# GpSimd's products in pieces, and seven of the first image's state-times-C products on GpSimd in a four-layer convolution and scan kernel

## The chip, the cores and the metric

The kernel runs on the 8 NeuronCores of one Trainium2 chip. The batch of 16 images is split over the cores, two images to a core, and the cores share nothing but the memory of the chip. The metric is the device time of the slowest core, in microseconds (us). Before the change it is 501.27 us in the median of three runs (498.68 to 501.77).

## The reference, cut to what matters

Four layers are applied to x of shape (16, 96, 32, 32), each as `x = x + layer(group_norm(x))`: an elementwise likelihood model, a long convolution by FFT, a selective state-space scan, and a 5x5 convolution whose filter is computed for every pixel. The change touches the last two:

```python
# layer 3, the scan: 192 channels d, 16 states n, 1024 pixels t in order
def step(h, inp):
    u_t, d_t, B_t, C_t = inp
    dA = jnp.exp(d_t[..., None] * A)
    h = dA * h + (d_t * u_t)[..., None] * B_t[:, None, :]
    y_t = jnp.einsum('bdn,bn->bd', h, C_t)
    return (h, y_t)

# layer 4, the 5x5 taps: 25 products of shifted pixels and filters, summed
f = jnp.einsum('bcij,cf->bijf', sx, filt_w).reshape(b, ho, wo, K, K, HEADS)
out = jnp.einsum('bhgklij,bijklh->bhgij', patches, f)
```

All of it is float32.

## The kernel before, in words

`setup` and `stage_a` do the first two layers. `stage_c` does the rest, and only it is touched. It goes through three turns of 24 steps `q` each. Turn 0 scans the first image, and beside that prepares the scan of the second. Turn 1 scans the second image, and beside that starts the tail of the first (its output product, its norm, its filters and its taps). Turn 2 finishes the tail of the first image and does that of the second.

The 192 channels with 16 states each make 24 tiles of 128 partitions (8 channels x 16 states) by 1024 pixels. One step handles one tile:

- SyncE loads the tile `du` (delta times u, each channel's row repeated over 16 partitions) from a scratch in the chip's memory into one of nine buffers `hs` (`load_du`, L1415), four steps ahead. A buffer is free again when the round of three tiles that used it has been summed (`s_y`).
- GpSimd multiplies it by B in place (`inflow`, L1337 to L1342).
- TensorE repeats the rows of delta into a PSUM tile `pd[q % 2]` (L1685), and ScalarE turns it into the decay with an exponential (L1829).
- VectorE runs the recurrence over the 1024 pixels (`scan_tile`, L2013). It writes the state over the decay in PSUM, or, for the tiles that `POOL_HC` names, into the `hs` buffer in SBUF, as GpSimd cannot read PSUM (`state`, L1344).
- The state is multiplied by C into the `hs` buffer (`times_c`, L1355 to L1358): by VectorE in the same step, or by GpSimd two steps later, after it has done the `inflow` of that step (L1903 to L1905). For the tiles that `POOL_HC` names, the PSUM tile is free as soon as the scan has ended, else only when the product has (`wait_rows_free`, L1348).
- TensorE sums three tiles over the states into `ysum` (`ysum`, L1562), at steps 4, 7, 10 and so on, and for the last round at step 1 of the next turn.

Beside this VectorE does the elementwise work of `log1p`, `step_times_u` and `lower` (L2035 to L2060), which makes delta and du of the next half of the channels or of the next image. After `lower` of the second image (turn 0, `q == 22`), SyncE stacks the rows of delta and loads the first `du` of that image (L1462, L1454).

Each of the 25 taps of an image is a product of 128 x 768 (`tap_product`, L1298) into one of seven buffers, added up by TensorE (`add_tap`, L1657). For the first image GpSimd does the 15 taps of `POOL_TAPS`: nine of them in steps 13 to 22 of turn 1, one at step 23, each behind that step's `inflow`, and five at steps 0, 3, 3, 5 and 7 of turn 2. VectorE does the other ten. The 25 taps of the second image are VectorE's. TensorE adds a tap one step after its product is due, in its own order, ahead of that step's `ysum`.

Every engine runs its instructions in the order written, and all waits are semaphore counts. GpSimd does `times_c` of tiles 4, 13 and 19 of the first image, and of 4, 9 and 19 of the second.

Of the kernel before, what the change touches and what calls it, by code (L numbers as in the profile page):

```python
# [26 lines left out]
ALU = mybir.AluOpType  # L27
# [3 lines left out]
BATCH, C, H, W = 16, 96, 32, 32  # L31
B = BATCH // CORES
L = H * W
# [42 lines left out]
HEADS = 8  # L76
TAPS = K5 * K5
# [3 lines left out]
SB = H // RB  # L81
# [971 lines left out]

POOL_HC = [(4, 13, 19), (4, 9, 19)]


TAP_ORDER = [(di, dj) for dj in (2, 1, 3, 0, 4) for di in range(K5)]
# [9 lines left out]
NP = 7  # L1069
# [60 lines left out]
def stage_c(nc, env, I, D, out):  # L1130

    with ExitStack() as ctx:
        early, late = Arena(env["early"]), Arena(env["late"])

        def sem(name):
            return ctx.enter_context(nc.semaphore(name))
# [18 lines left out]
        u, gate1, bst, cst = [], [], [], []  # L1155
# [13 lines left out]
        xs = late.take([128, K5, SH, C])  # L1169
        fs = late.take([128, SB, TAPS * HEADS])  # L1170
        tapped = [late.take([128, SB * C]) for i in range(NP)]
# [37 lines left out]
        s_dbu = Signal(sem("dbu_done"), NSCAN)  # L1209
        s_h = Signal(sem("scan_done"), NSCAN)  # L1210
        s_hc = [Signal(sem("hc_done_dve")), Signal(sem("hc_done_pool"))]
# [6 lines left out]
        s_mul = [Signal(sem("tap_product_dve")), Signal(sem("tap_product_pool"))]  # L1218
# [17 lines left out]
        def wait(eng, signal, turn, n):  # L1236

            value = signal.at(turn, n)
            if value > 0:
                eng.wait_ge(signal.sem, value)  # L1240
# [19 lines left out]
        def shared(eng, signal, pools, img, q):  # L1260

            mine = q in pools[img]
            eng.wait_ge(signal[mine].sem, sum((n in pools[e]) == mine for e in range(img + 1) for n in range(q + 1 if e == img else NSCAN)))
# [5 lines left out]
        def on_pool(d, n):  # L1269

            return n in POOL_TAPS[d]
# [23 lines left out]
                e, m = divmod(m, TAPS)  # L1295
                eng.wait_ge(s_add.sem, tap_count(e, m if summed(e, m) else m + 1, summed))

        def tap_product(engine, d, n):  # L1298

            di, dj = TAP_ORDER[n]  # L1300
            k = di * K5 + dj
            return engine.tensor_tensor(  # L1302
                tapped[(d * TAPS + n) % NP][:].rearrange("p (s h g) -> p s h g", s=SB, h=HEADS),
                xs[:, dj, di:di + SB, :].rearrange("p s (h g) -> p s h g", h=HEADS),
                fs[:, :, k * HEADS:(k + 1) * HEADS].unsqueeze(3).broadcast_to([128, SB, HEADS, C // HEADS]), ALU.mult)

        def steps_at(steps, q):

# [2 lines left out]
        def taps_of(d, on):  # L1311

            return [n for n in range(TAPS) if TAPS_AT[d][n] == on]
# [9 lines left out]
        def wait_operands(eng, d, n):  # L1323

            wait(eng, s_fs, d, 4)
            dj = TAP_ORDER[n][1]
            if dj == HALO:
                wait(eng, s_xs, d, 3)
            else:
                wait(eng, s_shift[dj], d, s_shift[dj].per)  # L1330
            wait_tap_free(eng, d, n)

        def tile(img, q):

            return hs[(img * NSCAN + q) % RING]

        def inflow(eng, engine, b, par, q):  # L1337

            turn, slot = divmod(b * NSCAN + q, RING)
            wait(eng, s_bc, b, s_bc.per)  # L1340
            eng.wait_ge(s_du[slot], 16 * (turn + 1))
            engine.tensor_tensor(tile(b, q)[:], tile(b, q)[:], bst[par][:], ALU.mult).then_inc(s_dbu.sem, 1)  # L1342

        def state(img, q):  # L1344

            return tile(img, q) if q in POOL_HC[img] else pd[q % 2]

        def wait_rows_free(eng, img, q):  # L1348

            if q in POOL_HC[img]:  # L1350
                wait(eng, s_h, img, q + 1)
            else:
                shared(eng, s_hc, POOL_HC, img, q)

        def times_c(eng, engine, img, par, q, k):  # L1355

            wait(eng, s_h, img, q + 1)
            engine.tensor_tensor(tile(img, q)[:], state(img, q)[:], cst[par][:], ALU.mult).then_inc(s_hc[k].sem, 1)  # L1358

        def sums_out(eng, copy, d, k):  # L1360

# [5 lines left out]
        def turns(eng, turn):  # L1367

            use = BankUse(True, True, False, [0] * SPARE, spare, join=True)
            turn(0, use, front=True, scan=True)  # L1370
            for b in range(1, B):
                use = BankUse(b < B - 1, True, True, use.after(), spare)
                turn(b, use, front=b < B - 1, scan=True, tail=True)

            use = BankUse(False, False, True, use.after(), [pd[0][:, 0:HALF], pd[0][:, HALF:L]])
            turn(B, use, tail=True)
# [108 lines left out]
        def _(t):  # L1485
# [76 lines left out]
            def ysum(b, r):  # L1562

                for i in range(3):
                    shared(t, s_hc, POOL_HC, b, 3 * r + i)
                for h in range(2):
# [322 lines left out]
        @block.gpsimd  # L1889
        def _(p):  # L1890
            nc.gpsimd.memset(eps[:], EPS).then_inc(ready, 1)
            nc.gpsimd.memset(seq_dt[:, 0:KCONV - 1], 0.0).then_inc(ready, 1)
            nc.gpsimd.memset(ones[:], 1.0).then_inc(ready, 1)
            for w in range(2):

                nc.gpsimd.memset(env["prod"][1][w][:, :, :, NF:FPAD], 0.0).then_inc(s_pad, 1)
            p.wait_ge(ready, 3)

            def turn(b, use, front=False, scan=False, tail=False):
                par = b % 2  # L1900
                for q in range(NSCAN):
                    if scan:
                        inflow(p, nc.gpsimd, b, par, q)  # L1903
                        if q - 2 in POOL_HC[b]:
                            times_c(p, nc.gpsimd, b, par, q - 2, 1)  # L1905
                    for d, step in ((b - 2, NSCAN + q), (b - 1, q)):
                        for n in taps_of(d, step) if tail and d >= 0 else []:
                            if on_pool(d, n):
                                wait_operands(p, d, n)
                                tap_product(nc.gpsimd, d, n).then_inc(s_mul[1].sem, 1)  # L1910


            turns(p, turn)

        @block.vector
        def _(v):
# [86 lines left out]
            def turn(b, use, front=False, scan=False, tail=False):  # L2003
# [58 lines left out]
                def tap(d, n):  # L2062

                    if not on_pool(d, n):
                        wait_operands(v, d, n)
                        tap_product(nc.vector, d, n).then_inc(s_mul[0].sem, 1)
                    if paired(d, n):
                        wait_product(v, d, n - 1)
                        wait_product(v, d, n)
                        a, z = tapped[(d * TAPS + n - 1) % NP], tapped[(d * TAPS + n) % NP]  # L2070
                        nc.vector.tensor_tensor(z[:], z[:], a[:], ALU.add).then_inc(s_pair.sem, 1)  # L2071

                for q in range(NSCAN):
# [12 lines left out]
                    if q < HLAG and tail:  # L2086
                        times_c(v, nc.vector, d, 1 - par, NSCAN + q - HLAG, 0)
                    if q >= HLAG and scan and q - HLAG not in POOL_HC[b]:
                        times_c(v, nc.vector, b, par, q - HLAG, 0)
# [261 lines left out]
```

## Time and profile before

| | |
|---|---|
| median of 3 runs | 501.27 us (498.68 to 501.77) |
| the profiled execution's own time | 502.18 us |
| its span, first to last instruction, slowest core | 500.4 us (cores: 491.5 to 500.4) |
| VectorE (DVE) busy | 391.7 us, 78%, 464 instructions |
| TensorE (PE) busy | 369.6 us, 74% |
| ScalarE (ACT) busy | 214.7 us, 43% |
| GpSimd (POOL) busy | 161.9 us, 32%, 97 instructions |
| first two layers, until 212.3 us | DVE busy 138.0 us, POOL 20.3 us |
| tail of the second image, from 443.3 us | DVE busy 36.9 us, POOL 0.2 us |

"Busy" is time in which an engine has an instruction under way. The 1.8 us between span and time lie outside the first and last instruction. Three stretches matter here: 212.3 to 327.3 us, which is turn 0; 327.3 to 384.9 us, steps 0 to 12 of turn 1; and 384.9 to 443.3 us, the rest of turn 1. What follows is turn 2.

### The profile page before, as it was taken

To read this page: it belongs to the slowest core of one execution; us is meant where nothing else is said; L and a number is where in the kernel's file an instruction comes from. 1 tells how busy PE (TensorE), PEld (TensorE's weight loads), DVE (VectorE), ACT (ScalarE), POOL (GpSimd) and SP (SyncE) were. 2 spreads that over 40 slices of the span, in tenths; PEclk is the share of its full clock that TensorE was granted. 3 is DMA by queue.
4 is the path that set the end of the run, shared out by engine and by line. 5 is a ranking of instruction groups with operands and counts; after the bars stand their busy time and mean duration, and the time that the engine had idled before them with its cause. 6 is when DMAs were issued, how large, how long until landed. Compare 5 with 4: busy or idle time off the path is not lost.

```text
span 500.4 us, 4212 instructions; the slowest of 8 cores (491.5 to 500.4 us)
## 1 busy us (share of the span) xinstructions
PE 369.6 (74%) x1354; PEld 160.3 (32%) x1354; DVE 391.7 (78%) x464; ACT 214.7 (43%) x281; POOL 161.9 (32%) x97
## 2 busy tenths in 40 slices
PE   1418999878795986676498862769557979868976
PEld 1107533223232421222133211213135435325543
DVE  3766676869876405779998999779999999954994
ACT  3253688956311426155825882265842122301000
POOL 0460000000100000073656656083845893940000
PEclk9855899979977597686879976658757898989999
DMA  4770050400000003693278581592576960000700
GB/s 83 160 164 3 0 137 22 114 2 0 0 0 3 1 0 83 158 233 94 65 191 224 138 195 46 116 255 72 155 190 160 244 159 3 1 0 8 207 5 31
DMA packets 17342, 46.52 MB, mean 93 GB/s; under 512 B 5115, under 2 KB 6841, under 8 KB 17197
## 3 DMA queue, kind: packets, MB, share of 16 engines
q1 hardware_dynamic: 17321, 46.26, 38.3%
q8 instruction: 11, 0.18, 0.2%
q14 instruction: 10, 0.08, 0.1%
HBM read 30.45 MB, written 2.62 MB: 66 GB/s over the span
## 4 chain that ended last, share of the span: by engine, by line
DVE 31%; PE 21%; issue 8%; ACT 4%; DMA 3%; SPq 1%; POOL 0%; DVEq 0%; ACTq 0%; POOLq 0%
DVE delta_rows L2013 12%; DVE late L1302 6%; PE spare L1520 3%; PE ysum L1570 3%; PE spare L1581 3%; DVE late L1358 3%; PE ysum L1666 2%; DMA late<-du_scratch 2%; PE delta_rows L1685 2%; DVE late L2013 2%; ACT delta_rows L1829 1%; PE delta_rows L153 1%; DMA late<-late 1%; PE spare L1666 1%; PE delta_rows L1529 1%
## 5 line engine op out<-in xcount | busy, mean ns | idle before, releaser
L1342 POOL TENSOR_TENSOR late<-late,early 128x1024 f32<-128x1024 f32 x48 | 101.9, 2135 | 85.7 <-DMA late<-du_scratch 84.8
L2013 DVE TENSOR_TENSOR_SCAN delta_rows<-delta_rows,late 128x1024 f32<-128x1024 f32 x42 | 96.1, 2287 | 8.2 <-POOL late L1342 5.1
L1829 ACT ACTIVATE delta_rows<-delta_rows,w_nega 128x1024 f32<-128x1024 f32 x48 | 52.1, 1086 | 112.4 <-PE delta_rows L1685 112.3
L1685 PE MATMUL delta_rows<-dstk,w_sel 96*128 96x512 f32 x96 | 45.7, 562 | 45.7 <-DVE late L1358 40.0
L1358 DVE TENSOR_TENSOR late<-delta_rows,early 128x1024 f32<-128x1024 f32 x42 | 51.4, 1223 | 1.3
L1570 PE MATMUL ysum<-late,w_ysel 128*32 128x512 f32 x192 | 43.6, 817 | 2.9 <-DVE late L1358 2.9
L1685 PEld LDWEIGHTS delta_rows<-dstk,w_sel 96*128 96x128 f32 x96 | 18.6, 226 | 79.0 <-DVE late L1358 49.3
L1302 DVE TENSOR_TENSOR late<-late 128x768 f32<-128x768 f32 x35 | 40.0, 1183 | 0.0
L1666 PE MATMUL spare<-late,w_eye 128*128 128x384 f32 x100 | 36.7, 509 | 3.5 <-DVE late L1302 3.4
L1358 POOL TENSOR_TENSOR late<-late,early 128x1024 f32<-128x1024 f32 x6 | 15.3, 2551 | 50.1 <-DVE late L2013 50.1
L589 DVE SCALAR_TENSOR_TENSOR early<-early,late,h 96x512 f32<-96x512 f32 x24 | 17.7, 737 | 16.1 <-ACT early L816 15.9
L902 PE MATMUL h<-early,late 128*96 128x512 f32 x48 | 28.8, 685 | 0.6 <-DVE late L578 0.6
L1666 PE MATMUL ysum<-late,w_eye 128*128 128x384 f32 x76 | 26.0, 493 | 4.0 <-DVE late L2071 4.0
L909 PE MATMUL h<-early,late 96*96 96x512 f32 x48 | 26.2, 628 | 2.6 <-DVE early L589 2.6
L1302 POOL TENSOR_TENSOR late<-late 128x768 f32<-128x768 f32 x15 | 25.1, 1687 | 5.2 <-DVE late L2118 5.2
L769 POOL TENSOR_TENSOR late<-late 96x1 f32<-96x1 f32 x4 | 2.2, 554 | 74.1 <-DVE late L641 74.1
L1666 PEld LDWEIGHTS spare<-late,w_eye 128*128 128x128 f32 x100 | 19.3, 198 | 17.5 <-DVE late L1302 6.0
L816 ACT ACTIVATE early<-h,late 96x512 f32<-96x512 f32 x24 | 16.3, 680 | 15.5 <-PE h L902 15.3
L597 DVE SCALAR_TENSOR_TENSOR late<-t,late,h 96x512 f32<-96x512 f32 x24 | 17.7, 739 | 2.4 <-ACT t L823 2.3
L823 ACT ACTIVATE t<-h,late 96x512 f32<-96x512 f32 x24 | 16.3, 680 | 6.5 <-PE h L909 6.1
L1666 PEld LDWEIGHTS ysum<-late,w_eye 128*128 128x128 f32 x76 | 14.0, 190 | 15.6 <-DVE late L2071 7.1
L1520 PE MATMUL spare<-early,w_wconv 96*96 96x512 f32 x32 | 17.4, 707 | 0.0
(266 smaller groups left out, 623.2 us busy)
## 6 DMA issues: line engine op xcount, KB each, us to landing
late<-du_scratch SPq DMA_DIRECT2D x48, 512.0 KB, 8.6
dstk<-early SPq DMA_DIRECT2D x16, 192.0 KB, 3.8
early<-late SPq DMA_DIRECT2D x21, 128.0 KB, 2.4
late<-late SPq DMA_DIRECT2D x4, 567.0 KB
early<-bc_scratch SPq DMA_DIRECT2D x4, 512.0 KB, 6.9
late<-late SPq DMA_DIRECT2D x4, 504.0 KB, 5.2
du_scratch<-early SPq DMA_DIRECT2D x4, 384.0 KB, 3.0
late<-late SPq DMA_DIRECT2D x2, 697.5 KB, 7.0
```

The costliest lines, as they stand in the source:

```text
L589: nc.vector.scalar_tensor_tensor(out=u2[k % 2][:], in0=t2[k % 2][:], scalar=env["tanh_f"][:, 3 + s:4 + s], in1=h2[k % 2][0:C], op0=ALU.mul ...
L902: nc.tensor.matmul(h2[k % 2][0:C], env["w2"][:, s, :], tin[par][side][:, s, half(h)], start=True, stop=True).then_inc(s_h2.sem, 1)
L909: nc.tensor.matmul(h3[k % 2][:], env["w3"][:, s, :], u2[k % 2][:], start=True, stop=True).then_inc(s_h3.sem, 1)
L1302: return engine.tensor_tensor(tapped[(d * TAPS + n) % NP][:].rearrange("p (s h g) -> p s h g", s=SB, h=HEADS), xs[:, dj, di:di + SB, :].re ...
L1342: engine.tensor_tensor(tile(b, q)[:], tile(b, q)[:], bst[par][:], ALU.mult).then_inc(s_dbu.sem, 1)
L1358: engine.tensor_tensor(tile(img, q)[:], state(img, q)[:], cst[par][:], ALU.mult).then_inc(s_hc[k].sem, 1)
L1520: mm = nc.tensor.matmul(spare[c][0:DC, :], env["wconv"][:, k, c * DC:c * DC + DC], seq[:, h * HALF + k:h * HALF + k + HALF], start=(k == 0 ...
L1570: mm = nc.tensor.matmul(py[p, half(h)], env["ysel"][:, g % 4, :], tile(b, 3 * r + i)[:, half(h)], start=False, stop=(g % 4 == 3))
L1666: mm = nc.tensor.matmul(inv_sum(d, k), env["eye128"][:], tapped[(d * TAPS + n) % NP][:, k * SB * C // 2:(k + 1) * SB * C // 2], start=Fals ...
L1685: mm = nc.tensor.matmul(pd[q % 2][:, half(h)], sel, dstk[j][:, half(h)], start=True, stop=True)
L1829: nc.scalar.activation(pd[q % 2][:], pd[q % 2][:], ACT.Exp, scale=env["nega"][:, c * NG + g:c * NG + g + 1]).then_inc(s_da.sem, 1)
L2013: nc.vector.tensor_tensor_scan(state(img, q)[:], pd[q % 2][:], tile(img, q)[:], 0.0, ALU.mult, ALU.add).then_inc(s_h.sem, 1)
```

## The change

Two things are changed. Each `tensor_tensor` that GpSimd does in `stage_c` is written as four instructions on a quarter of the columns each: `inflow` and `times_c` in quarters of 256 columns, the taps in four parts of two of their eight rows, 192 columns each. Only the last of the four raises the semaphore. And `POOL_HC` of the first image goes from the three tiles 4, 13, 19 to the seven tiles 1, 4, 7, 10, 13, 16, 19. The second image's three, and which taps are GpSimd's, stay.

```diff
-POOL_HC = [(4, 13, 19), (4, 9, 19)]
+POOL_HC = [(1, 4, 7, 10, 13, 16, 19), (4, 9, 19)]
...
-        def tap_product(engine, d, n):
+        def tap_product(engine, d, n, parts=1):
 
             di, dj = TAP_ORDER[n]
             k = di * K5 + dj
-            return engine.tensor_tensor(
-                tapped[(d * TAPS + n) % NP][:].rearrange("p (s h g) -> p s h g", s=SB, h=HEADS),
-                xs[:, dj, di:di + SB, :].rearrange("p s (h g) -> p s h g", h=HEADS),
-                fs[:, :, k * HEADS:(k + 1) * HEADS].unsqueeze(3).broadcast_to([128, SB, HEADS, C // HEADS]), ALU.mult)
+            rows = SB // parts
+            for s in range(0, SB, rows):
+                last = engine.tensor_tensor(
+                    tapped[(d * TAPS + n) % NP][:].rearrange("p (s h g) -> p s h g", s=SB, h=HEADS)[:, s:s + rows],
+                    xs[:, dj, di + s:di + s + rows, :].rearrange("p s (h g) -> p s h g", h=HEADS),
+                    fs[:, s:s + rows, k * HEADS:(k + 1) * HEADS].unsqueeze(3).broadcast_to([128, rows, HEADS, C // HEADS]), ALU.mult)
+            return last
...
-            engine.tensor_tensor(tile(b, q)[:], tile(b, q)[:], bst[par][:], ALU.mult).then_inc(s_dbu.sem, 1)
+            for part in quarters():
+                last = engine.tensor_tensor(tile(b, q)[:, part], tile(b, q)[:, part], bst[par][:, part], ALU.mult)
+            last.then_inc(s_dbu.sem, 1)
+
+        def quarters():
+
+            return [slice(i * L // 4, (i + 1) * L // 4) for i in range(4)]
...
-            engine.tensor_tensor(tile(img, q)[:], state(img, q)[:], cst[par][:], ALU.mult).then_inc(s_hc[k].sem, 1)
+            for part in quarters() if k else (slice(0, L),):
+                last = engine.tensor_tensor(tile(img, q)[:, part], state(img, q)[:, part], cst[par][:, part], ALU.mult)
+            last.then_inc(s_hc[k].sem, 1)
...
-                                tap_product(nc.gpsimd, d, n).then_inc(s_mul[1].sem, 1)
+                                tap_product(nc.gpsimd, d, n, 4).then_inc(s_mul[1].sem, 1)
```

## Rows read from the trace of the kernel before

**Rows 1.** Busy time by stretch: us, then each engine's busy us (x instructions), clock, DMA.
```profile
212.30:327.30 115.00, 80.94 (x251) 27.08 (x250) 104.38 (x72) 63.64 (x68) 60.63 (x28) 0.78 0.62 147
327.30:384.90 57.60, 37.78 (x121) 16.16 (x115) 54.47 (x46) 33.24 (x36) 32.43 (x15) 0.70 0.63 160
384.90:443.30 58.40, 50.52 (x174) 25.32 (x172) 57.95 (x35) 13.25 (x12) 48.28 (x26) 0.91 0.40 99
```

**Rows 2.** Groups by line and form: xcount, busy us, mean ns, idle before and releaser.
```profile
L1342 POOL TENSOR_TENSOR late<-late,early 128x1024 f32<-128x1024 f32 x48 | 101.9, 2135 | 85.7 <-DMA late<-du_scratch 84.8 <-issue 0.4
L2013 DVE TENSOR_TENSOR_SCAN delta_rows<-delta_rows,late 128x1024 f32<-128x1024 f32 x42 | 96.1, 2287 | 8.2 <-POOL late L1342 5.1 <-ACT delta_rows L1829 3.0
L1358 DVE TENSOR_TENSOR late<-delta_rows,early 128x1024 f32<-128x1024 f32 x42 | 51.4, 1223 | 1.3
L1302 POOL TENSOR_TENSOR late<-late 128x768 f32<-128x768 f32 x15 | 25.1, 1687 | 5.2 <-DVE late L2118 5.2
L1358 POOL TENSOR_TENSOR late<-late,early 128x1024 f32<-128x1024 f32 x6 | 15.3, 2551 | 50.1 <-DVE late L2013 50.1
L2055 DVE TENSOR_TENSOR early<-early 96x1024 f32<-96x1024 f32 x3 | 8.7, 2903 | 0.1
```

**Rows 3.** Instructions in order of time, POOL, from 242 us: start, us, what, idle before.
```profile
242.36 2.89 POOL L1358 TENSOR_TENSOR late<-late,early 128x1024 f32<-128x1024 f32 x1 [11.56 <-DVE late L2013]
245.22 4.93 POOL L1342 TENSOR_TENSOR late<-late,early 128x1024 f32<-128x1024 f32 x2
...
282.16 9.83 POOL L1342 TENSOR_TENSOR late<-late,early 128x1024 f32<-128x1024 f32 x5
...
385.06 1.50 POOL L1302 TENSOR_TENSOR late<-late 128x768 f32<-128x768 f32 x1 [5.17 <-DVE late L2118]
```

**Rows 4.** The same view of POOL's small products, 33.5 to 39 us.
```profile
33.89 3.14 POOL L784 TENSOR_TENSOR w_wconv<-early 96x192 f32<-96x192 f32 x4
37.00 0.52 POOL L785 TENSOR_TENSOR w_bdt<-w_perd 96x2 f32<-96x2 f32 x1
37.47 0.82 POOL L786 CAST w_sel<-early 96x768 fp32r<-96x768 f32 x1
```

**Rows 5.** The same view of DVE, 205 to 450 us.
```profile
225.89 3.06 DVE L2143 TENSOR_TENSOR x<-x,early 96x1024 f32<-96x1024 f32 x1
...
242.20 1.20 DVE L2050 TENSOR_TENSOR early<-early 96x1024 f32<-96x1024 f32 x1
243.43 2.90 DVE L2055 TENSOR_TENSOR early<-early 96x1024 f32<-96x1024 f32 x1
...
281.53 2.30 DVE L2013 TENSOR_TENSOR_SCAN delta_rows<-delta_rows,late 128x1024 f32<-128x1024 f32 x1 [0.29 <-ACT delta_rows L1829]
...
301.45 2.28 DVE L2013 TENSOR_TENSOR_SCAN late<-delta_rows,late 128x1024 f32<-128x1024 f32 x1
...
439.69 2.29 DVE L2013 TENSOR_TENSOR_SCAN delta_rows<-delta_rows,late 128x1024 f32<-128x1024 f32 x1
...
447.03 1.22 DVE L2018 TENSOR_TENSOR early<-ysum,early 96x1024 f32<-96x1024 f32 x1 [3.79 <-PE ysum L1570]
```

**Rows 6.** The same view of all engines, 311 to 332 us, between the images.
```profile
314.63 1.21 DVE L2060 TENSOR_TENSOR early<-early 96x1024 fp32r<-96x1024 f32 x1
...
315.87 0.57 SPq L1385 DMA_DIRECT2D dstk<-early  x1
...
317.15 0.64 SPq L1425 DMA_DIRECT2D late<-du_scratch  x1
...
325.26 2.00 POOL L1342 TENSOR_TENSOR late<-late,early 128x1024 f32<-128x1024 f32 x1 [13.67 <-DMA late<-du_scratch]
...
327.29 2.30 DVE L2013 TENSOR_TENSOR_SCAN delta_rows<-delta_rows,late 128x1024 f32<-128x1024 f32 x1 [4.52 <-POOL late L1342]
```

**Rows 7.** The same view of PE, 439 to 449 us: the last sum over states.
```profile
443.38 3.60 PE L1570 MATMUL ysum<-late,w_ysel 128*32 128x512 f32 x12 [2.88 <-DVE late L1358]
```

**Rows 8.** VectorE's taps of the first image: stretch, us, busy (x), clock, DMA.
```profile
384.90:443.30 58.40, 17.63 (x10) 0.91 0.40 99
```

## The prediction

> **What bounds the kernel now.** I read the busy time by stretch first. From 212.3 to 443.3 us, the two scanning turns, VectorE is busy 104.4 of 115.0, 54.5 of 57.6 and 58.0 of 58.4 us [rows 1]: it sets the pace, and its only long wait, 4.52 us, is between the images [rows 6]. GpSimd is busy 60.6, 32.4 and 48.3 us in the same stretches [rows 1], so it has 54, 25 and 10 us free. The groups by line say what fills both: on VectorE 42 scans of 2.29 us and 42 products with C of 1.22 us; on GpSimd 48 products of 2.14 us, 6 with C of 2.55 us and 15 taps of 1.69 us [rows 2]. The view in order of time shows two things more. Five plain GpSimd products in a row take 9.83 us, 1.97 us each [rows 3]. And the two engines hold each other up: VectorE's L2055, begun at 243.43, lasts 2.90 us where its neighbour L2050 takes 1.20, and ends one such duration after GpSimd's product ends at 245.25; the two GpSimd products that start at 245.22 take 4.93 us, 1.00 more than two plain ones [rows 3, 5]. The scan and the product with C read one operand from PSUM and show no such stretching (2287 and 1223 ns are plain means, [rows 2]).
>
> **What a piece costs.** No row shows quarters, but small two-input products stand in the first stage: one of 2 columns at 37.00 has the next instruction behind it at 37.47, so 0.47 us; four of 192 columns begin at 33.89 and the next begins at 37.00, 0.78 us each [rows 4]. With 1.97 us for 1024 columns these lie near a line of 0.47 us for the instruction and 1.46 ns for a column (192 columns by it: 0.75 us). So the 0.47 us is paid per instruction even back to back, and four quarters of 256 columns cost 4 x (0.47 + 0.37) = **3.37 us** instead of 1.97. A tap of 768 columns takes 1.50 us [rows 3], 1.46 without the overlap at its end; the rest after 0.47 is 1.0 us, and four parts cost 4 x (0.47 + 0.25) = **2.87 us**. Ends: nothing extra (1.97 and 1.46), if instructions without a semaphore between them run into one another, and 0.55 fixed, if the 192-column ones' 0.78 is the truer row (3.7 and 3.2). I take 0.47, as three rows agree.
>
> The Trainium skill's GPSIMD Engine Reference (Performance pitfalls for Q7 kernels) says that a small read command costs about 102 cycles that don't overlap with the one before. If that were the whole cost of a cut, at the 1.2 GHz of the same page some 0.09 us (an estimate), the sum would be the first rival's below. The 2-column row at 0.47 us speaks against it.
>
> **Contention.** Each VectorE instruction with both inputs in SBUF (L2143, L2038, L2044, L2050, L2055, L2060, L2033, the taps) can hold a GpSimd piece up. [rows 3, 5] price one at 1.00 us where it ran in full, and nothing where GpSimd was idle. Part of it now falls in a piece's fixed 0.47 us, so I take 0.75 us for the long ones and 0.6 for a tap. Bounds: 0 and 1.13.
>
> **Turn 0.** GpSimd now has 24 products and 7 with C, 31 x 3.37 = 104 us, in place of 60.6. It starts at 212.3 as before (the first `du` lands then). Up to the product for tile 19 it has 20 + 6 of them: 87.6 us, plus nine contended instructions of VectorE, 6.8 us, waits absorbed in part, plus about 1 us of waits for scans 4 and 7: scan 19 starts at about 307.5, where it started at 301.45 [rows 5]. In steady state a group of three tiles costs GpSimd 4 x 3.37 = 13.5 us and VectorE 3 x 2.29 + 2 x 1.22 = 9.3 us: **GpSimd is the bound from about tile 11 on**, and what VectorE sheds goes into waiting. TensorE's `ysum` now waits for GpSimd's C product, 3.4 us behind VectorE's, and the next decay behind it; that still ends about 1.4 us before GpSimd's product for the same tile, so I cost it at nothing. SyncE's loads follow `ysum` and keep over 10 us of lead.
>
> What of this reaches the next image? The chain there is `lower`, 314.63 to 315.84, the stacking and load, 315.87 and 317.15, GpSimd's first product at 325.26 and the scan at 327.29: 9.4 us from `lower` to product [rows 6]. `lower` comes some 13 us behind scan 19, so at 320.7; first product 330.1 (GpSimd is through with tile 23 by 326.6), plus 3.4: scan 0 of the second image starts at 333.5, **+6.2 us**.
>
> **Turn 1.** S is the start of its scan 0. Up to step 12 GpSimd has 12 + 1 products and 2 with C, about 50 us, against VectorE's 57.6 [rows 1]: hidden, and VectorE's L2055 and L2060 are held up some 1.3 us less. The first tap follows the filters, at S + 57.8 before (385.06, [rows 3]), S + 56.5 now. From there to the product for tile 23: nine taps (25.8), ten products (33.7), one with C (3.4), and ten contended VectorE taps (6): 68.9 us, so scan 23 starts at S + 125.4. Before it was 439.69 - 327.29 = 112.4 [rows 5, 6]. **+13.0 us.**
>
> **Turn 2.** Behind it GpSimd has the taps 19 to 24, 17.2 us. TensorE adds 19 and 20 ahead of its last `ysum`. Before, that `ysum` started at 443.38, 3.7 us after the scan [rows 5, 7]; now tap 20 ends at 5.7, and its addition takes 1 more: **+3.1 us** on the chain to 447.03 [rows 5]. Taps 21 to 24 fall under the output product and the norm.
>
> Seven products with C instead of three, moved off VectorE (4 x 1.14 us apart), give next to nothing: they sit where GpSimd is the bound. Even with GpSimd free they would give little, since after a scan whose product VectorE skips the next decay is late: scan 14 waited 0.29 us although a 1.2 us instruction (L2018) had filled the gap [rows 5].
>
> **Sum.** 6.2 + 13.0 + 3.1 = 22.3. Against the profiled execution's own 502.18 us (span 500.4 and 1.8 around it) that is 524.5; that execution is 0.9 over the median of 501.27, so **523.5 us**, 4.5% slower.
>
> **Rivals.**
> *The pieces are nearly free* (faster). The place is GpSimd's sequence of four instructions without a wait. If a cut costs under about 0.1 us, GpSimd needs about 2.3 us a product and VectorE stays the bound everywhere. Then VectorE is blocked for a quarter, not a whole product. Now it loses 1.9 us on L2143 (3.06 against 1.20), 3 x 1.7 on L2055 [rows 2, 5] and 17.63 - 10 x 0.95 = 8.1 on its taps [rows 8], 15 us in all; two thirds come back, and 1 to 2 us from the moved products: 501.3 - 11 = 490. It decides below about 0.3 us fixed. For it: GpSimd's pieces carry no semaphore but the last. Against: [rows 4]. 10%.
> *Half the cost is hidden* (no change). At 0.35 us fixed a product is 2.9 us and a tap 2.4: turn 0 is VectorE's again with 3 us gained, turn 1 runs from S + 56.5 through 53 + 6 us to S + 116, 3.5 lost, the tail 1.5: 503. 6%.
> *GpSimd is dearer still* (slower). At 0.55 fixed: 26 x 0.33 + 20 x 0.33 + 1 = 16 us less what waits absorb, 14 more; and contention at 1.13 a piece adds 7: 545. The Trainium skill's SBUF — State Buffer (Who interferes with whom) says that the loser of the shared port blocks for the whole instruction of the other; with that in each case contention alone would give 531. The 1.00 us in [rows 3] is close to it, but shows one case. 8%.
> The forecast has 76%.
>
> **Numbers.** The forecast's own bounds: contention 0 gives 511, fixed 0.40 gives 511, 0.50 with full contention 537. Leaving out the first rival and the far end of the third, the range is **506 to 541**. A difference of 1% is about what can be told from none. Faster by over 1%: 0.10. Within 1%: 0.06. Slower: 0.84.
>
> **What would show it.** GpSimd busy near 275 us, not 162, with starts of quarters 0.84 us apart and of tap parts 0.72; VectorE idle for GpSimd's product with B in tens of us in turn 0 and the second half of turn 1, not 5; the first scan of the second image about 6 us later, its last about 19. L2055 and the contended taps under 2 us. I am wrong if quarters follow one another in under 0.7 us, if VectorE stays busy over 95% in turn 1, or if the wait is TensorE's on `ysum` rather than VectorE's on GpSimd.

## The result, and the profile after

The changed kernel takes **494.99 us** (median of 6 runs, 493.99 to 495.31), against 501.7 us for the kernel before beside it: a ratio of 0.9869, with an interval of 0.9842 to 0.9896. It is 1.3% faster. The kernels run now and then in a slower state, with a lower granted clock on the cores of one die or both; medians and ratios here are over the runs outside it. The forecast was 523.5 us and slower, and the result lies outside its range of 506 to 541.

The groups of the changed kernel's slowest core (line, engine, form, xcount | busy us, mean ns | idle before and releaser), answering to [rows 2]:

```profile
L1346 POOL TENSOR_TENSOR late<-late,early 128x256 f32<-128x256 f32 x192 | 124.5, 682 | 67.5 <-DMA late<-du_scratch 67.5
L2024 DVE TENSOR_TENSOR_SCAN delta_rows<-delta_rows,late 128x1024 f32<-128x1024 f32 x38 | 86.9, 2288 | 15.5 <-ACT delta_rows L1840 9.3 <-POOL late L1346 6.2
L1368 DVE TENSOR_TENSOR late<-delta_rows,early 128x1024 f32<-128x1024 f32 x38 | 46.5, 1224 | 1.2
L1368 POOL TENSOR_TENSOR late<-late,early 128x256 f32<-128x256 f32 x40 | 31.6, 820 | 26.8 <-DVE late L2024 26.8
L1304 POOL TENSOR_TENSOR late<-late 128x192 f32<-128x192 f32 x60 | 29.3, 519 | 3.9 <-DVE late L2129 3.9
L2066 DVE TENSOR_TENSOR early<-early 96x1024 f32<-96x1024 f32 x3 | 4.6, 1544 | 0.1
L2049 DVE SCALAR_TENSOR_TENSOR early<-early 96x1024 f32<-96x1024 f32 x3 | 5.7, 1915 | 0.0
```

A quarter lasts 682 ns, not the 840 and more of the forecast. 48 products with B cost GpSimd 124.5 us in place of 101.9. VectorE's L2066, the L2055 of before, fell from 2903 to 1544 ns. Against that its L2049 (L2038 before) rose to 1915, and it waits 9.3 us for the exponential (ACT L1840) where it waited 3.0.

Instructions of GpSimd in order of time (start, us, what, idle before), answering to [rows 3]:

```profile
267.51 7.20 POOL L1346 TENSOR_TENSOR late<-late,early 128x256 f32<-128x256 f32 x12
...
320.87 2.43 POOL L1346 TENSOR_TENSOR late<-late,early 128x256 f32<-128x256 f32 x4 [10.38 <-DMA late<-du_scratch]
...
381.94 1.93 POOL L1304 TENSOR_TENSOR late<-late 128x192 f32<-128x192 f32 x4 [3.90 <-DVE late L2129]
383.82 3.14 POOL L1346 TENSOR_TENSOR late<-late,early 128x256 f32<-128x256 f32 x4
386.93 1.92 POOL L1304 TENSOR_TENSOR late<-late 128x192 f32<-128x192 f32 x4
```

Twelve quarters take 7.20 us, 0.60 each from start to start: a product is 2.39 us, where whole it is 1.97. A tap in four parts takes 1.88, where whole it is 1.46. So three cuts cost 0.42 us, **0.14 us a cut**.

VectorE in order of time, answering to [rows 5, 6], and in a fence of its own the busy time of its ten taps of the first image, as in [rows 8]:

```profile
224.91 1.23 DVE L2154 TENSOR_TENSOR x<-x,early 96x1024 f32<-96x1024 f32 x1
...
323.33 2.30 DVE L2024 TENSOR_TENSOR_SCAN delta_rows<-delta_rows,late 128x1024 f32<-128x1024 f32 x1 [4.32 <-POOL late L1346]
...
434.12 2.30 DVE L2024 TENSOR_TENSOR_SCAN delta_rows<-delta_rows,late 128x1024 f32<-128x1024 f32 x1 [2.42 <-ACT delta_rows L1840]
...
439.96 1.22 DVE L2029 TENSOR_TENSOR early<-ysum,early 96x1024 f32<-96x1024 f32 x1 [2.28 <-PE ysum L1581]
```

```profile
384.90:427.00 42.10, 10.85 (x10) 0.91 0.49 118
```

On the two slowest cores scan 0 of the second image came at 323.33 in place of 327.29, its last scan 110.8 us later in place of 112.4, and the gating product (L2018 before) 5.8 us after that in place of 7.3. The ten taps take 10.85 us in place of 17.63. On the median of the eight cores of each profile the gains are smaller: 1.7 us from the first scan to scan 0 of the second image, 1.4 from there to the last scan, and 1.3 from that to the gating product. From the first scan to the end of the program it is 279.7 us before and 275.1 now. The slowest core of before was the one where L2143 was held up to 3.06 us.

Within turn 1 the two halves go opposite ways on the median core: steps 0 to 12 rose from 61.8 to 63.1 us, steps 13 to 23 fell from 50.2 to 47.7. In steps 0 to 12, on the slowest cores, L2049 takes 2.72 us instead of 1.20, and five small instructions (L2036, L2037, L2044, L2122 and L2123) take 3.4 us in place of 1.8; that is more than the 1.9 us that L2066 and L2071 give back.

### The profile page after: what moved, and what is told of

It is laid out like the page before. It is cut to its first block, busy times and chain, and to the rows that moved or that the text cites. A ratio compares the mean times of both kernels' runs of the same rounds, so it can differ in the third digit from the quotient of the medians.

```text
span 493.3 us, 4431 instructions; the slowest of 8 cores (489.6 to 493.3 us)
## 1 busy us (share of the span) xinstructions
PE 370.8 (75%) x1354; PEld 160.9 (33%) x1354; DVE 378.6 (77%) x460; ACT 214.6 (44%) x281; POOL 204.7 (42%) x320
## 4 chain that ended last, share of the span: by engine, by line
PE 27%; DVE 24%; issue 6%; ACT 4%; DMA 2%; POOL 2%; SPq 1%; DVEq 0%; ACTq 0%; POOLq 0%
DVE delta_rows L2024 9%; PE spare L1677 6%; PE ysum L1581 4%; PE spare L1531 3%; PE spare L1592 3%; DVE late L1304 3%; PE ysum L1677 3%; DVE late L1368 3%; PE delta_rows L1696 2%; DMA late<-du_scratch 2%; DVE late L2024 1%; ACT delta_rows L1840 1%; DVE early L2049 1%; PE delta_rows L153 1%; DVE early L2055 1%
## 5 line engine op out<-in xcount | busy, mean ns | idle before, releaser
L1346 POOL TENSOR_TENSOR late<-late,early 128x256 f32<-128x256 f32 x192 | 124.5, 682 | 67.5 <-DMA late<-du_scratch 67.5
L1840 ACT ACTIVATE delta_rows<-delta_rows,w_nega 128x1024 f32<-128x1024 f32 x48 | 52.2, 1087 | 111.3 <-PE delta_rows L1696 111.2
L2024 DVE TENSOR_TENSOR_SCAN delta_rows<-delta_rows,late 128x1024 f32<-128x1024 f32 x38 | 86.9, 2288 | 15.5 <-ACT delta_rows L1840 9.3
L1368 DVE TENSOR_TENSOR late<-delta_rows,early 128x1024 f32<-128x1024 f32 x38 | 46.5, 1224 | 1.2
L1368 POOL TENSOR_TENSOR late<-late,early 128x256 f32<-128x256 f32 x40 | 31.6, 820 | 26.8 <-DVE late L2024 26.8
L1581 PE MATMUL ysum<-late,w_ysel 128*32 128x512 f32 x192 | 42.6, 799 | 0.0
L1304 DVE TENSOR_TENSOR late<-late 128x768 f32<-128x768 f32 x35 | 33.2, 990 | 0.0
L1304 POOL TENSOR_TENSOR late<-late 128x192 f32<-128x192 f32 x60 | 29.3, 519 | 3.9 <-DVE late L2129 3.9
L2024 DVE TENSOR_TENSOR_SCAN late<-delta_rows,late 128x1024 f32<-128x1024 f32 x10 | 22.8, 2277 | 0.0
L514 POOL TENSOR_TENSOR late<-late 96x512 f32<-96x512 f32 x2 | 2.5, 1272 | 40.6 <-ACT late L837 40.6
```

What stands on the lines that cost most here:

```text
L1304: last = engine.tensor_tensor(tapped[(d * TAPS + n) % NP][:].rearrange("p (s h g) -> p s h g", s=SB, h=HEADS)[:, s:s + rows], xs[:, dj, di ...
L1346: last = engine.tensor_tensor(tile(b, q)[:, part], tile(b, q)[:, part], bst[par][:, part], ALU.mult)
L1368: last = engine.tensor_tensor(tile(img, q)[:, part], state(img, q)[:, part], cst[par][:, part], ALU.mult)
L1581: mm = nc.tensor.matmul(py[p, half(h)], env["ysel"][:, g % 4, :], tile(b, 3 * r + i)[:, half(h)], start=False, stop=(g % 4 == 3))
L1840: nc.scalar.activation(pd[q % 2][:], pd[q % 2][:], ACT.Exp, scale=env["nega"][:, c * NG + g:c * NG + g + 1]).then_inc(s_da.sem, 1)
L2024: nc.vector.tensor_tensor_scan(state(img, q)[:], pd[q % 2][:], tile(img, q)[:], 0.0, ALU.mult, ALU.add).then_inc(s_h.sem, 1)
```

## The experiments

### The two halves of the change

Pieces alone, `POOL_HC` as before:

```diff
-POOL_HC = [(1, 4, 7, 10, 13, 16, 19), (4, 9, 19)]
+POOL_HC = [(4, 13, 19), (4, 9, 19)]
```

> GpSimd's instructions in quarters as in the change, but the first image's products with C as before (tiles 4, 13, 19). Theory A, a cut costs 0.14 us and the gain is that VectorE waits for a quarter and not for a whole product: 493 to 496 us, the whole gain or a little more, since VectorE's 4 extra products (4.6 us) take the place of about 6 us in which it waits for the exponential. Theory B, the gain is the seven products: 499 to 502 us.

Measured: 496.21 us, ratio 0.9893 (0.9861 to 0.9925). That is 0.2 us above theory A's range and far from theory B's: the pieces alone bring the whole gain, within what can be told. On the median core the time from the first scan on is 274.7 us, beside 275.1 in the changed kernel.

The seven products alone, every GpSimd instruction whole:

```diff
-            for part in quarters():
+            for part in pieces(1):
...
-            for part in quarters() if k else (slice(0, L),):
+            for part in pieces(1) if k else (slice(0, L),):
...
-                                tap_product(nc.gpsimd, d, n, 4).then_inc(s_mul[1].sem, 1)
+                                tap_product(nc.gpsimd, d, n, 1).then_inc(s_mul[1].sem, 1)
```

> The seven products of the first image on GpSimd, but each GpSimd instruction whole as before. Theory A: 500 to 503 us, no gain, and VectorE's L2055-type instructions (here a few lines lower) still at about 2.9 us and its ten taps of the first image at about 17 us in all. Theory B: 493 to 497 us.

Measured: 500.43 us, ratio 0.9975 (0.9951 to 0.9999). The seven products are worth about a quarter of a per cent, and half at most. The group rows of this kernel show why: L2070, the L2055 of before, is as long as it was, the ten taps of the first image take 17.41 us, and the wait for the exponential has doubled from the 3.0 us of [rows 2].

```profile
L2028 DVE TENSOR_TENSOR_SCAN delta_rows<-delta_rows,late 128x1024 f32<-128x1024 f32 x38 | 86.9, 2288 | 9.8 <-ACT delta_rows L1844 6.0 <-POOL late L1346 3.6
L2070 DVE TENSOR_TENSOR early<-early 96x1024 f32<-96x1024 f32 x3 | 8.7, 2904 | 0.1
```

### What an instruction costs, and who is held up

GpSimd products by themselves, six in a row at each width:

```diff
+            [nc.gpsimd.tensor_tensor(a[0:128, i * 256:(i + 1) * 256], a[0:128, i * 256:(i + 1) * 256], b[0:128, i * 256:(i + 1) * 256], ALU.mult) for i in range(5)]
```

> Not the reference's work: only GpSimd products of several widths, six in a row, on 128 and on 96 partitions, with a semaphore on each or on the last alone, and then 24 quarters (or 6 whole ones) beside six VectorE instructions of 1024 columns. The output is a constant. Theory A1: start to start is 0.14 us plus 1.78 ns a column for all, so 0.48 for 192 and 0.60 for 256 columns, and nothing for the semaphore. Theory A2: there is a floor of 0.47 us, so 2, 64 and 128 columns all take 0.47. Theory A3: the semaphore costs 0.33 us, so 0.80 with one on each and 0.47 less without. Theory A4: 96 partitions cost more than 128 (0.67 for 192 columns). Beside VectorE: if the shared access is handed over at each end of an instruction, a VectorE instruction with two SBUF operands starts at most 0.6 us late behind a quarter and 2.0 behind a whole one; one with PSUM as an operand is never late.

The view in order of time, first of GpSimd and then of VectorE (start, us, what):

```profile
11.19 0.80 POOL L28 TENSOR_TENSOR a<-a,b 128x2 f32<-128x2 f32 x5
...
16.58 2.77 POOL L37 TENSOR_TENSOR a<-a,b 128x192 f32<-128x192 f32 x5
19.31 0.59 POOL L38 TENSOR_TENSOR a<-a,b 128x192 f32<-128x192 f32 x1
...
19.98 3.44 POOL L40 TENSOR_TENSOR a<-a,b 128x256 f32<-128x256 f32 x5
...
42.29 11.53 POOL L49 TENSOR_TENSOR a<-a,b 128x1024 f32<-128x1024 f32 x5
...
57.20 2.77 POOL L55 TENSOR_TENSOR a<-a,b 96x192 f32<-96x192 f32 x5
...
68.03 3.32 POOL L61 TENSOR_TENSOR a<-a,b 128x192 f32<-128x192 f32 x6
```

```profile
86.42 9.54 DVE L99 TENSOR_TENSOR c<-c,e 128x1024 f32<-128x1024 f32 x6 [69.97 <-POOL a L67]
131.20 6.88 DVE L105 TENSOR_TENSOR c<-ps,e 128x1024 f32<-128x1024 f32 x6 [12.85 <-POOL a L77]
147.68 17.62 DVE L108 TENSOR_TENSOR c<-c,e 128x1024 f32<-128x1024 f32 x6 [9.60 <-POOL a L81]
```

Start to start it is 0.15 us for 2 columns, 0.55 for 192, 0.68 for 256 and 2.30 for 1024: 0.15 us plus 2.1 ns a column. There is no floor (A2 falls), the semaphore on each costs nothing (L61, A3 falls), and 96 partitions cost as much as 128 (L55, A4 falls). Of A1 the fixed part holds (0.14 expected); the slope is 2.1 ns here and 1.78 in the kernel, and what makes that difference I did not try. The Trainium skill's GPSIMD Engine Reference (Performance pitfalls for Q7 kernels) has about 102 cycles for each small read command. By its 1.2 GHz one command would make 0.09 us and two, one for each operand, 0.17 (estimates); the 0.15 us of these rows lies near the second, and that the read commands are its cause is not shown.

VectorE's six products with both operands in SBUF take 1.59 us each beside quarters and 2.94 beside whole products; with an operand from PSUM 1.15. The Trainium skill's SBUF — State Buffer (Who interferes with whom) says the same: a VectorE instruction with two SBUF inputs and a GpSimd one that reads SBUF shut each other out, one at a time, and a PSUM operand keeps out of it.

### More and fewer parts

Halves, and eighths, of everything (two kernels, `pieces(2)` and `pieces(8)`, the taps in 2 and 8):

> The change with two parts instead of four everywhere. A cut costs 0.14 us by the trace of the changed kernel (1.97 us whole, 2.39 in four), so a product takes 2.1 us. If what counts is how long VectorE is held: between whole and quarters, 496 to 498 us. If the cost of the cuts counts more: 492 to 494 us.

> The change with eight parts in place of four. Each cut costs 0.15 us on GpSimd as the alone-run measured, so a product takes 8 x 0.15 + 1.82 = 3.0 us and a tap 2.4. If GpSimd's own time now bounds the second half of the second image's turn (theory A2), its last ten scans take 60 us in place of 47.6 with quarters, and the whole 503 to 508 us. If the cuts only ever help VectorE, 490 to 495 us.

Halves: **490.97 us**, ratio 0.9785 (0.9755 to 0.9814), the fastest kernel here, below the range for both views. Eighths: 524.74 us, ratio 1.0474 (1.0428 to 1.052), slower than either view had it. VectorE's longest instructions with eighths, its view in order of time:

```profile
224.91 9.05 DVE L2158 TENSOR_TENSOR x<-x,early 96x1024 f32<-96x1024 f32 x1
...
348.72 3.46 DVE L2053 SCALAR_TENSOR_TENSOR early<-early 96x1024 f32<-96x1024 f32 x1
...
369.64 8.15 DVE L2075 TENSOR_TENSOR early<-early 96x1024 fp32r<-96x1024 f32 x1
...
428.08 6.39 DVE L1304 TENSOR_TENSOR late<-late 128x768 f32<-128x768 f32 x1
```

Instructions of 1.2 us (the last of 0.95) stood 3.5 to 9 us. GpSimd's pieces ran on back to back through the 9.05, at 0.37 us each, up to the one at 232.75, and that one took 1.49 where its neighbours took 0.41, as if it then stood aside for VectorE. A stretched piece ends two of the others too (1.49 us at 376.57, 1.16 at 433.52). So the two engines did not take turns here: **VectorE was passed over at some twenty piece ends in a row.** The first three of these, and one of 5.24 at 317.86, are 21 us of waiting before scan 13 of the second image; the last lies in a stretch where GpSimd is never idle, so it need not count. With quarters it is rarer: in the changed kernel one of 2.72 (L2049, at 337.30, let in only when GpSimd's run of 24 pieces ended at 338.94; 2.56 to 2.73 on all eight cores), and one of 4.74 in the kernel with pieces alone, on the core whose rows these are:

```profile
224.60 1.24 DVE L2152 STREAM_TRANSPOSE early<-spare 96x1024 f32<-96x1024 f32 x1
225.87 4.74 DVE L2154 TENSOR_TENSOR x<-x,early 96x1024 f32<-96x1024 f32 x1
```

With halves, no VectorE instruction between its first and last scan passes 2.4 us on any core.

By stage, for the second half of the second image's turn (scan 13 to scan 23, median of the eight cores, added up from the traces): before 50.2 us with VectorE idle 0.3 and GpSimd 9.4; quarters 47.7, idle 4.4 and 0.0; halves 43.8, idle 0.3 and 2.2; eighths 57.6, idle 6.8 and 0.0. With quarters GpSimd is the bound there, and with halves VectorE is. The view that GpSimd's own time counts had 60 us for this stretch with eighths, near the 57.6. What it left out lies ahead of that stretch, where the 21 us of hold-ups are: with eighths turn 0 is 11.3 us longer than with quarters, and steps 0 to 12 of turn 1 are 4.6 us longer (median core).

### Is it GpSimd that bounds that half?

```diff
-POOL_TAPS = [(1, 3, 5, 7, 9, 11, 13, 15, 17, 19, 20, 21, 22, 23, 24), ()]
+POOL_TAPS = [(1, 3, 5, 7, 9, 13, 17, 19, 20, 21, 22, 23, 24), ()]
```

> The change, with two of the first image's taps (11 and 15) moved from GpSimd to VectorE. If GpSimd is the bound of the second half of the second image's turn with quarters, it loses 3.8 us there and VectorE, idle 4.4 us there, takes 2 us more: that stage falls from 47.6 to about 45.5 us and the whole by 1 to 2.5 us against the change. If VectorE is the bound, it rises by 2 us.

Measured: 493.03 us, ratio 0.9841 (0.9809 to 0.9872); the stage fell from 47.7 to 45.5 us and VectorE's idle time in it from 4.4 to 0.3, as the first view had it. The total, 2 us lower, is within the two intervals' overlap; the stage is what shows it. Of VectorE's 4.4 us with quarters, on the slowest core, 1.73 is a wait for GpSimd's product and 2.42 one for the exponential of the last tile, which TensorE fed late: it had stood 3.55 us for GpSimd's tap at 425.06.

### What the moved products are worth with halves

Halves with the three tiles of before, and with tiles 1, 4, 13 and 19:

> Halves in place of quarters, and the first image's products with C as in the kernel before (4, 13, 19). If the seven products are worth nothing, 490 to 492 us as the halves with seven; if they are worth the 4.6 us that they take off VectorE, 495 us.

> Halves, and the first image's products with C of tiles 1, 4, 13 and 19 on GpSimd. In the changed kernel VectorE waited for the exponential behind scans 7, 10 and 16 (0.98, 2.09, 1.60 us), and not behind 1, 4 and 19, which other VectorE work follows. If that is the rule, this loses none of the gain of the moved products: 489 to 491 us, about 1 us under the halves with three and with seven. If not, it equals them.

Measured: 493.0 us, ratio 0.9843 (0.9811 to 0.9875), and 491.38 us, ratio 0.9813 (0.9784 to 0.9843), beside 0.9785 for seven. The intervals overlap all round, those of seven and three only just, and three lies between its two views. In the profiles the time from the first scan on is 269.2, 270.5 and 269.7 us for seven, three and four (median core), while the start of that scan, which none of these edits touches, came at 215.1, 217.4 and 217.2. So the order that I expected, four the best, is not shown, and seven over three is at best a fraction of a per cent.

VectorE's waits for the exponential do follow the rule that other work must fill the gap. With seven tiles, in the changed kernel, scan 11 waits 2.09 us behind tile 10, with nothing else to do; behind tiles 1, 4 and 19, where other work follows, there is none:

```profile
262.76 2.28 DVE L2024 TENSOR_TENSOR_SCAN late<-delta_rows,late 128x1024 f32<-128x1024 f32 x1
267.13 2.30 DVE L2024 TENSOR_TENSOR_SCAN delta_rows<-delta_rows,late 128x1024 f32<-128x1024 f32 x1 [2.09 <-ACT delta_rows L1840]
```

### When is VectorE passed over?

Two runs by themselves: an unbroken row of GpSimd pieces, and beside it VectorE products at changing moments, on 128 or 96 partitions, behind a spacer, a scan or a transpose.

> Not the reference's work: a long unbroken row of GpSimd products (256, 128 or 1024 columns each), and beside it seven VectorE products of 1024 columns with both operands in SBUF, each behind a spacer that reads PSUM, of a different length each time. The output is a constant. VectorE's product is on 128 or on 96 partitions. In the changed kernel and its variants only 96-partition instructions were held up for several pieces (2.7, 4.7 and 9.1 us for 1.2 us of work). Theory P: it is the partitions, so on 128 each product takes 1.2 to 1.8 us, on 96 some take over 2.5. Theory Q: it is the moment at which it comes, so both kinds have long ones. Theory R: a piece's end always hands over, so all take at most 1.2 us plus one piece, and the long ones in the kernels have another cause.

> Not the reference's work, and the output is a constant. Again an unbroken row of GpSimd products of 256 or 128 columns; beside it six VectorE products of 96 partitions with both operands in SBUF, each straight behind what stands before it in the kernel: a scan that writes PSUM, a scan that writes SBUF, a transpose out of PSUM with the product in place, and a one-column instruction with the product in place. The long hold-ups in the kernels stood behind a scan (L2049, 2.7 us) and behind the transpose (L2154, 4.7 and 9.1 us). Theory S: what stands ahead decides, and at least one phase shows products of over 2.5 us. Theory Q: all stay at 1.2 us plus at most one piece, as behind the PSUM spacer, and the cause lies elsewhere.

None was passed over. With 256 and 128 columns the products took 1.21 to 1.72 us in the first and 1.18 to 1.63 in the second; with 1024 columns 2.55 to 2.96. Theories P, Q (of the first run) and S fall, R and Q (of the second) hold for what was tried: there a piece's end always handed over. Two rows with eighths already spoke against P and S: the tap of 6.39 us is on 128 partitions, and it and the 8.15 us stand behind a product with C, neither a scan nor a transpose. So the long hold-ups in the kernels need something that these runs lack. **What it is stays open.** Things that differ, none of them tried, are the pieces' own speed (2.1 ns a column alone, 1.78 in the kernel), GpSimd's waits for semaphores between its products, and the other engines and transfers at work.

## Why the prediction was wrong, point by point

- *What bounds the kernel*: right. VectorE sets the pace, and the two engines hold each other up.
- **What a piece costs: the step that failed.** It put 0.47 us on every instruction; 0.14 (in the kernel) and 0.15 (alone) were measured. Two of its three points had stood beside VectorE. Here is VectorE's view of the kernel before, beside [rows 4]:

```profile
34.20 0.64 DVE L562 TENSOR_SCALAR early<-early 128x400 f32<-128x400 f32 x1
34.87 2.60 DVE L567 SCALAR_TENSOR_TENSOR early<-early 128x400 f32<-128x400 f32 x3
37.50 1.00 DVE L568 TENSOR_SCALAR early<-early 128x400 f32<-128x400 f32 x1
```

  The three L567, each with two tensor inputs in SBUF, take 0.84 us each and 0.57 elsewhere. The last runs from 36.62 to 37.47, and the instruction behind the 2-column one, whose spacing gave the 0.47 us, starts at 37.47, when L567 ends. On all eight cores the two moments agree within 0.01 us. The 192-column products start at 33.894, 34.570, 35.243 and 36.120: 0.67 us beside VectorE's L561 and L562, and 0.88 beside the L567, where 0.55 is the time alone. So the 0.47 us was, by this reading, a hold-up and no fixed cost; the alone-run shows that a plain 2-column product takes 0.15, while the 2-column instruction itself (an addition, both inputs the same strided column) was not run alone.
- The prediction's own bound of "nothing extra" was nearer than its value, and so was the 0.09 us a cut (an estimate) that it worked out from the Trainium skill's GPSIMD Engine Reference (Performance pitfalls for Q7 kernels). It set the 2-column row against it. Its own sign of being wrong, quarters under 0.7 us apart, came: they are 0.60 apart.
- *Contention*: a little more than it took, 0.72 us a tap against 0.6 (turn 1 below). Of its list L2033 has one tensor input only, though it did lengthen, from 0.81 to 1.06 us.
- *Turn 0, +6.2*: wrong through that step. With 2.39 us GpSimd's 31 products are 74 us in 105, and VectorE stays the bound. Measured from the first scan to scan 0 of the second image: 1.7 us less on the median core. On the slowest, scan 0 came 4.0 us earlier.
- *Turn 1, +13.0*: the picture was right and the size wrong. Steps 0 to 12 were not quite hidden: the first tap came 58.6 us after scan 0, not 56.5. From there GpSimd is the bound: with the measured 2.39 and 1.88 the same sum gives 11 x 2.39 + 9 x 1.88 + contention = 43.2 + 7.2 = 50.4 us, from 381.94 to 432.34. So contention was 0.72 us for each of VectorE's ten taps. Scan 23 starts at 434.12, 52.2 us behind the first tap; before it was 54.6, bound by VectorE with its taps held up.
- *Turn 2, +3.1*: wrong in sign, and not by the price alone. The last `ysum` waited about 0.2 us for the taps' additions, and ran in about half the time. First the kernel before, busy time of the stretch by engine (us, then PE, PEld, DVE, ACT, POOL, clock, DMA); then the changed kernel, TensorE in order of time and the same view of its stretch:

```profile
443.00:447.00 4.00, 3.60 (x12) 0.68 (x12) 0.23 (x1) 0.00 (x0) 0.50 (x1) 0.57 0.00 0
```

```profile
432.73 5.33 PE L1677 MATMUL spare<-late,w_eye 128*128 128x384 f32 x16
437.99 1.92 PE L1581 MATMUL ysum<-late,w_ysel 128*32 128x512 f32 x12
```

```profile
438.00:441.50 3.50, 2.08 (x14) 0.58 (x14) 1.22 (x1) 0.00 (x0) 3.50 (x9) 1.00 0.00 0
```

  Before, on this core, the granted clock in the stretch was 0.57, near the lower of the two levels (1.2 of 2.4 GHz), and the 12 matmuls took 3.60 us; now it is 1.00 and they take 1.92. TensorE had stood idle for 2.88 us ahead of them [rows 7], and now works right up to them. But the idle time alone does not decide it. Core 3 of the kernel before had the same, with a granted clock of 1.00:

```profile
436.16 1.92 PE L1570 MATMUL ysum<-late,w_ysel 128*32 128x512 f32 x12 [2.88 <-DVE late L1358]
```

  The other seven cores took 2.88 to 3.60 us there; in the changed kernel all eight take 1.92. The gain goes with the clock, and what sets the clock is not shown. It is a gain that no term of the prediction had in view.
- *The moved products are worth next to nothing*: right, though not because GpSimd is the bound. The wait for the exponential takes the gain, the second reason that the prediction gave.
- *The first rival* (pieces nearly free, 490 us) is what happened in kind, with 10%. It was still 5 us too low for quarters: GpSimd bounds the second half of the second image's turn, and L2049 is passed over. That halves, at 490.97, come to about its figure is chance, as it was worked out for quarters.
- *Chances*: 0.84 on slower rested on one row's price, while the prediction itself said that below 0.3 us a piece the sign turns. The measured 0.14 lies on that side; where exactly the sign turns was not tried. The price deserved wider odds.

## What to carry to other kernels

Where GpSimd's elementwise products hold up a VectorE that sets the pace, cutting them into pieces can pay: here each cut cost about 0.15 us and, with two parts, VectorE waited for half a product at most. Two parts gave 2.2%, four 1.3% and eight lost 4.7%. So cut little: stop before GpSimd's own time becomes the bound, and look for single VectorE instructions that grow long again. A price per instruction is taken from rows that nothing else disturbed, starts and not means, and from the same operation; where the sign hangs on it, one stray row is not enough.

## What the runs showed of the hardware that I had not expected

- A VectorE instruction with two SBUF operands can be passed over at many ends of GpSimd instructions in a row: 9.05 us for 1.2 us of work, through pieces 0.37 us apart. So it can wait for far more than one instruction of the other engine; runs of pieces alone did not bring it about.
- The fixed part of a GpSimd product was 0.15 us, and a semaphore on each or 96 in place of 128 partitions changes nothing (192 columns are 0.55 us from start to start each way: 3.32 us for six with one each, 2.77 for five without).
- The 0.47 us between a GpSimd instruction of 2 columns and the next ended when VectorE's L567 ended, within 0.01 us on eight of eight cores. A short instruction's spacing can be another engine's time.
- The same 12 matmuls, after the same 2.88 us of idle TensorE, took 1.92 us on one core and 2.88 to 3.60 on seven, with the granted clock.
